# Layer 9's broadcast of C: selection matmuls and PSUM copies in place of DMA broadcasts

**Profiler page.** How to read it: one execution, slowest core, us unless ns; L and a number is a source line. 1 busy time by engine, 2 the same in 40 slices (tenths; PEclk the granted TensorE clock), 3 DMA queues, 4 the chain that set the end, 5 groups by cost and what they waited for, 6 DMA issues and landing times. The chain is left out here.

```text
span 1827.2 us, 29616 instructions
## 1 busy us (share of the span) xinstructions
PE 1644.9 (90%) x9892; PEld 1216.7 (67%) x9908; DVE 1163.4 (64%) x3187; ACT 927.0 (51%) x2344; POOL 686.1 (38%) x870
## 2 busy tenths in 40 slices
PE   7998999899999989866999789887899898999997
PEld 6886677678888864435888546664567554555686
DVE  4455667657777774655555464883455557999866
ACT  3212778445555557742433106641344289999342
POOL 1113212223333341333333244456333225999412
PEclk9999989999999998987999999978999998999999
DMA  6002610275490005015333440002433501111021
GB/s 244 30 30 70 123 29 2 99 243 185 157 295 1 1 23 255 28 42 172 112 112 94 151 163 1 1 22 84 144 101 100 200 19 47 52 47 47 1 71 47
DMA packets 52536, 166.52 MB, mean 91 GB/s; under 512 B 8473, under 2 KB 29721, under 8 KB 48002
## 3 DMA queue, kind: packets, MB, share of 16 engines
q1 hardware_dynamic: 39570, 131.80, 21.5%
q0 software_dynamic: 10080, 24.69, 4.2%
q10 hardware_dynamic: 2736, 8.13, 1.5%
HBM read 135.62 MB, written 64.79 MB: 110 GB/s over the span
## 5 line engine op out<-in xcount | busy, mean ns | idle before, releaser
L201 PE MATMUL ps<-R 128*128 128x512 f32 (+4 forms) x1824 | 321.1, 342 | 19.9 <-ACT AR L1601 9.7
L204 ACT ACTIVATE AR<-AR 128x128 f32<-128x128 f32 (+3 forms) x547 | 267.0, 557 | 132.3 <-DVE AR L218 94.1
L201 PEld LDWEIGHTS ps<-R 128*128 128x128 f32 (+1 forms) x1824 | 256.7, 194 | 70.4 <-issue 14.7
L326 PEld LDWEIGHTS ps<-cf,AR 128*128 128x128 f32 (+1 forms) x1134 | 140.7, 144 | 127.3 <-issue 60.0
L326 PE MATMUL ps<-cf,AR 128*128 128x128 f32 (+1 forms) x1134 | 200.1, 286 | 20.1 <-DVE AR L207 7.0
L201 PE MATMUL ps<-AR 64*128 64x128 f32 (+6 forms) x1374 | 210.3, 323 | 8.4 <-DVE AR L207 4.8
L201 PE MATMUL ps<-W,AR 128*128 128x256 f32 (+3 forms) x1184 | 197.4, 344 | 7.9 <-ACT AR L1619 7.9
L201 PEld LDWEIGHTS ps<-AR 128*128 128x128 f32 (+2 forms) x1374 | 156.8, 188 | 37.5 <-issue 24.0
L201 PEld LDWEIGHTS ps<-W,AR 128*128 128x128 f32 (+2 forms) x1184 | 150.1, 160 | 36.2 <-issue 17.6
L221 DVE TENSOR_TENSOR_SCAN AR<-AR,ps 128x512 f32<-128x512 f32 x128 | 155.6, 1220 | 21.2 <-PE ps L326 7.4
L207 POOL TENSOR_TENSOR AR<-AR,CR 128x512 f32<-128x512 f32 x128 | 162.9, 1277 | 15.7 <-DVE AR L221 13.6
(11 more groups left out here) (283 smaller groups left out, 3007.7 us busy)
## 6 DMA issues: line engine op xcount, KB each, us to landing
xs<-in_zero SPq DMA_DIRECT2D x33, 1060.0 KB, 33.0
Y<-xs SPq DMA_DIRECT2D x110, 132.5 KB
W<-in_wts SPq DMA_DIRECT2D x4, 2048.0 KB, 8.1
CR<-shd SPq DMA_DIRECT2D x32, 256.0 KB, 3.1
W<-in_wts SPq DMA_DIRECT2D x5, 1280.0 KB, 7.4
WL<-in_gl SPq DMA_DIRECT2D x3, 2048.0 KB, 12.2
AR<-in_gs SPq DMA_DIRECT2D x1, 6144.0 KB, 31.5
W<-zs SPq DMA_DIRECT2D x12, 512.0 KB, 6.9
```

What stands on the lines that cost most here:

```text
L201: return self.e.matmul(o, l, r, start=start, stop=stop, skip_group_check=True)
L204: return self.e.activation(o, i, f, bias=bias, scale=scale)
L326: return e.e.transpose(o, i, ident[0:n, 0:n])
```

**Starting point.**

- median of three runs: 1828.98 us (1809.94 to 1831.79)
- profiled execution: 1828.98 us, its span 1827.2 us
- granted TensorE clock, mean: 0.944
- busy over the span: PE 90%, VectorE 64%, ScalarE 51%, GpSimd 38%
- the 128 scans of layer 9: start from 1520.5 to 1693.1 us
- the 32 broadcasts of C: 256 KB each, 3.1 us from issue to landing
- granted clock, 1520 to 1560 us: 0.92
- granted clock, 1560 to 1700 us: 1.00

**Task.**

```python
Bm, Cm, dt = (_rms(Bm), _rms(Cm), _rms(dt))
dt = jax.nn.softplus(dt @ dt_proj_w + dt_proj_b)
...
dA = jnp.exp(dt32[..., None] * A)
dBu = (dt32 * u)[..., None] * Bm.astype(jnp.float32)[:, :, None, :]
C32 = Cm.astype(jnp.float32)
def step(s, inp):
    dA_t, dBu_t, C_t = inp
    s = dA_t * s + dBu_t
    y = jnp.einsum('bdn,bn->bd', s, C_t)
    return (s, y)
...
y = y + u * D_param
y = y * jax.nn.silu(gate)
return y.astype(x.dtype) @ out_proj_w
```

**Modification.** C and B, turned together (32 rows), are split by GpSimd into three bf16 parts that add up to the fp32 value (hi, mid, low), laid on partitions 0 to 31, 32 to 63 and 64 to 95. For each state q, TensorE multiplies a constant selection matrix (bf16, 96 rows, a one in each of three) with these parts: one matmul of 512 columns writes C's row on all 128 partitions of PSUM bank 6. ScalarE (even q) or VectorE (odd q) copies the bank into one of two SBUF buffers, which GpSimd reads as before. The stores to DRAM and the 32 broadcasts are gone. The selection matrices come in with one DMA of 512 KB, issued two layers earlier.

```diff
+                e.e.dma_start(CR[:, 5120:7168].bitcast(U16), A["sel"][:, 5120:7168]).then_inc(s_sel, 16)
...
-            def sp_spread_C(self, e, q):
+            def pe_spread(self, e, q):
                 T, n = self.T, q // 16
-                e.wait_ge(*T.Cstored.at(16 * n + 16))
...
-                e.wait_ge(*T.seen.at(4 * (q - 2)))
-                e.e.dma_start(self.C[q % 3], shd[16 + q % 16, four(n)].partition_broadcast(128)).then_inc(self.C_in(q).sem, 16)
+                e.wait_ge(*T.parts.at(n + 1))
+                e.wait_ge(*T.Ccopied.at((q + 1) // 2))
+                e.wait_ge(*T.Ctaken.at(q // 2))
+                e.wait_ge(s_sel, 16)
+                e.mm(banks[6], sel[0:96, 40 + q % 16, :], self.hi[n][0:96, :], True, True).then_inc(T.spreadC.sem, 1)
...
# TensorE's loop
                         self.pe_inflow(e, i + 1)
                     if i >= 2:
                         self.pe_sum(e, i - 2)
+                    if i % 4 == 1 and i < 124:
+                        self.pe_spread(e, i // 4 + 1)
...
+            def dve_take_C(self, e, q):
+                T = self.T
+                e.wait_ge(*T.spreadC.at(q + 1))
+                e.wait_ge(*T.seen.at(4 * (q - 1)))
+                e.e.tensor_copy(self.C[q % 2], banks[6]).then_inc(T.Ctaken.sem, 1)
...
# VectorE's loop, behind the scan of step i
+                    if i % 8 == 2:
+                        self.dve_take_C(e, i // 4 + 1)
...
+            def act_take_C(self, e, q):
+                T = self.T
+                e.wait_ge(*T.spreadC.at(q + 1))
+                e.wait_ge(*T.seen.at(4 * (q - 1)))
+                e.e.copy(self.C[q % 2], banks[6]).then_inc(T.Ccopied.sem, 1)
...
# ScalarE's loop
                         self.act_inflow(e, q + 1, c)
+                        if c == 2 and q % 2 == 1:
+                            self.act_take_C(e, q + 1)
...
+            def pool_parts(self, e, n):
+                T, hi, mid, r = self.T, self.hi[n], self.mid, self.bcT
+                e.wait_ge(*T.split8.at(4 * n + 4))
+                e.e.tensor_copy(hi[0:32, :], r[0:32, :]).then_inc(e.sem, e.up())
+                e.settle()
+                e.tt(r[0:32, :], r[0:32, :], hi[0:32, :], ALU.subtract).then_inc(e.sem, e.up())
...
+                e.e.tensor_copy(hi[64:96, :], r[0:32, :]).then_inc(T.parts.sem, 1)
+                e.wait_ge(*T.parts.at(n + 1))
...
# GpSimd: the split of the first half goes between the first four and the last four powers
-                for b in range(8):
+                for b in range(4):
+                    self.pool_pow(e, b)
+                self.pool_parts(e, 0)
+                for b in range(4, 8):
                     self.pool_pow(e, b)
...
+                self.pool_parts(e, 1)
...
                 for i in range(128):
                     e.wait_ge(*T.scanned.at(i + 1))
-                    e.wait_ge(*self.C_in(i // 4).at(16 * (i // 12 + 1)))
-                    e.tt(self.H[i % 4], self.H[i % 4], self.C[i // 4 % 3], ALU.mult).then_inc(T.seen.sem, 1)
+                    e.wait_ge(*T.Ccopied.at((i // 4 + 2) // 2))
+                    e.wait_ge(*T.Ctaken.at((i // 4 + 1) // 2))
+                    e.tt(self.H[i % 4], self.H[i % 4], self.C[i // 4 % 2], ALU.mult).then_inc(T.seen.sem, 1)
```

More of the change, by code:

```diff
@@ L112, in constants @@
                 al[:, g, col:col + n] = np.where(ok, v, NEG)
+    sel = np.zeros((128, NSEL, 128), np.float32)
+    f = np.arange(128)
+    for part in range(3):
+        for i in range(24):
+            sel[32 * part + (128 * i + f) // 96, i, f] = 1.0
+        for i in range(32):
+            sel[32 * part + i, 24 + i, f] = 1.0
+        for i in range(25):
+            sel[32 * part + np.minimum((128 * i + f) // 176, 16), 56 + i, f] = 1.0
     rf = np.zeros((128, RFN), np.float32)
@@ L137, in constants @@
     rb8[0, RB8["region"][0]:RB8["region"][1]] = REGION * (32 + ex)
-    return cf, bits(cb), al.reshape(128, 4096), rf, bits(rb), rf8, bits(rb8)
+    return cf, bits(cb), al.reshape(128, 4096), bits(sel.reshape(128, NSEL * 128)), rf, bits(rb), rf8, bits(rb8)
 WIN = (((1, 0, 32, 0), (0, 0, 32, 32)),
@@ L167 @@
           "sprod": "seen", "saturned": "spreadC", "sacopied": "summedup", "sdown": "logged", "sycopied": "xproj",
-          "based": "squared", "spread4": "fed", "Cin2": "spreadC", "gathered4": "gatedout"}
+          "based": "squared", "spread4": "fed", "gathered4": "gatedout"}
 class Signal:
@@ L295, in build @@
         s_own = {n: sem("s_own_" + n) for n in ("pe", "dve", "act", "pool", "sp")}
-        s_x, s_c, s_n, s_y, s_al, s_m, s_out = (sem("s_" + n) for n in ("x", "c", "n", "y", "al", "m", "out"))
+        s_x, s_c, s_n, s_y, s_al, s_sel, s_m, s_out = (sem("s_" + n) for n in ("x", "c", "n", "y", "al", "sel", "m", "out"))
         s_w = [sem(f"s_w{i}") for i in range(3)]
@@ L322, in build @@
         alibi = CR[:, 0:8192].bitcast(F32).rearrange("p (g n) -> p g n", g=8)
+        sel = CR[:, :].rearrange("p (i f) -> p i f", f=128)
         def tp(e, o, i):
@@ L4129, in __init__ @@
                 self.HP = [tail[:, 524 * i:524 * (i + 1)].rearrange("p (b t) -> p b t", b=4) for i in range(3)]
-                self.C = [CR[:, 5120 + 1024 * i:6144 + 1024 * i].bitcast(F32) for i in range(2)] + [tail[:, four(0)]]
+                self.C = [tail[:, four(i)] for i in range(2)]
                 self.D = quarters(tail[:, 1024:1536])
@@ L4134, in __init__ @@
                 self.rm = early.ring(8, 4)
-                self.dT, self.CT = room.take(512), [room.take(512), behind[:, 2048:2560]]
+                self.dT, self.bcT = room.take(512), room.take(512)
+                self.hi = [behind[:, 2048 + 256 * n:2304 + 256 * n].bitcast(BF16) for n in range(2)]
+                self.mid = room.take(512, BF16)
                 self.cw = smc("cw").rearrange("p (c k) -> p c k", c=4)
                 self.T = stage(minusA=1, zeros=1, tapped=1, cleared=1, diagonal=1, made=8, filled=8, raised=6, summed4=2,
-                               silued=8, xproj=8, squared=8, summed=8, pow=8, scaled8=8, turned8=8, split8=8,
+                               silued=8, xproj=8, squared=8, summed=8, pow=8, scaled8=8, turned8=8, split8=8, parts=2,
                                dproj=8, absexp=8, onemore=8, logged=8, fed=8, duturned=8, ducopied=8, inflow=128, xin=128,
-                               decay=128, scanned=128, Cstored=32, Cin0=176, Cin1=176, Cin2=160, seen=128, summedup=128, gate=8,
+                               decay=128, scanned=128, spreadC=32, Ccopied=16, Ctaken=16, seen=128, summedup=128, gate=8,
                                gateraw=4, gated=8, gatedout=8, wout=8)
@@ L4172, in pe_turn_parts @@
                 tp(e, k[:, 160:288], self.dd[b])
-                tp(e, k[0:16, 288:416], self.BC[:, b, 16:32]).then_inc(T.turned8.sem, 1)
+                tp(e, k[0:32, 288:416], self.BC[:, b, :]).then_inc(T.turned8.sem, 1)
             def pe_dproj(self, e, m, k):
@@ L4183, in pe_turn_fed @@
                 pe_turn(e, self.temps[m][:, 1, :], k).then_inc(T.duturned.sem, 1)
[L4185 to L4191, removed]
-            def sp_spread_C(self, e, q):
-                T, n = self.T, q // 16
-                e.wait_ge(*T.Cstored.at(16 * n + 16))
-                if q == 2:
-                    e.wait_ge(*T.raised.at(6))
-                    e.wait_ge(*T.summed4.at(2))
-                e.wait_ge(*T.seen.at(4 * (q - 2)))
-                e.e.dma_start(self.C[q % 3], shd[16 + q % 16, four(n)].partition_broadcast(128)).then_inc(self.C_in(q).sem, 16)
+            def pe_spread(self, e, q):
+                T, n = self.T, q // 16
+                e.wait_ge(*T.parts.at(n + 1))
[3 more added lines that the diff above has]
+                e.mm(banks[6], sel[0:96, 40 + q % 16, :], self.hi[n][0:96, :], True, True).then_inc(T.spreadC.sem, 1)
             def pe_inflow(self, e, i):
@@ L4284, in pe @@
                     self.pe_turn_fed(e, 4 + c, banks[2 + c])
+                e.wait_ge(*T.gated.at(1))
+                self.pe_spread(e, 0)
                 e.wait_ge(*T.ducopied.at(7))
@@ L4433, in act_take_parts @@
                 e.wait_ge(*T.dproj.at(4 * (b // 4)))
+                e.wait_ge(*T.parts.at(b // 4))
                 e.e.copy(self.dT[:, tok(b % 4)], k[:, 160:288])
-                e.e.copy(self.CT[b // 4][0:16, tok(b % 4)], k[0:16, 288:416]).then_inc(T.split8.sem, 1)
+                e.e.copy(self.bcT[0:32, tok(b % 4)], k[0:32, 288:416]).then_inc(T.split8.sem, 1)
             def act_absexp(self, e, m, k):
@@ L4531, in act @@
                 self.act_decay(e, 0)
+                self.act_take_C(e, 0)
                 self.act_decay(e, 1)
@@ L4547, in pool_pow @@
                 e.tt(rm[:, 0:3], rm[:, 0:3], half[:, 0:3], ALU.pow).then_inc(T.pow.sem, 1)
+            def pool_parts(self, e, n):
[4 more added lines that the diff above has]
+                e.tt(r[0:32, :], r[0:32, :], hi[0:32, :], ALU.subtract).then_inc(e.sem, e.up())
+                e.settle()
```

(24 more changed lines are left out.)

**Estimate beforehand.** The prediction took the loop to be bound by engines all nearly full, TensorE without a gap. To 1829 us it added 12.5 us (about 10 for copies, 2 for ScalarE's wait, 0.5 for the first copy): 1841 us, range 1822 to 1856 us.

**Outcome.** Change in run time: +1.1%.

The changed kernel takes 1844.26 us (median of 4 runs, 1835.52 to 1844.9), against 1827.61 us before (also 4 runs): a ratio of 1.0112, 95% interval 1.007 to 1.0155. The medians are 16.7 us apart; the ratio puts it at about 20 us. Its profiled execution took 1837.1 us and has a span of 1835.3 us, only 8.1 us above that of before. The loop alone is the cleaner measure, because the part ahead of it differs from execution to execution: the first scan starts at 1511.64 us here and at 1520.52 us before. From the first scan to the end of the last, the loop took 173.8 us before (1520.52 to 1640.27 + 54.06) and takes 192.9 us now (1511.64 to 1698.30 + 6.21). That is 19.1 us, about the whole measured difference.

A forecast was written before the change was run, and what follows sets the result against it.

The forecast's parts named there:

- 10 us for the copies: In the loop: 16 PSUM copies each on VectorE and ScalarE, overlapping with the matmuls, lengthen it by about 10 us.
- 2 us for ScalarE's wait: In the loop: ScalarE waits in its order for the selection matmul and its next input reaches TensorE late, 2 us.
- 0.5 us for the first copy: The first copy of C's row from PSUM adds about 0.5 us.
- TensorE bounds the loop and has no gap in its stream: In the loop: TensorE is busy 40.00 of 40 us, with 0.43 + 0.86 = 1.29 us for a step.
- removing the broadcasts frees nothing: In the loop: taking the broadcast DMA away frees nothing on the path that sets the end.
- The sign that was read, no wait of GpSimd for a DMA: In the profile before: GpSimd's product waited 8.9 us in all, for scans; no row shows it waiting for the broadcast DMA.
- The selection matmuls: In TensorE's loop stream: 32 matmuls of 512 columns at 0.2 to 0.43 us, 7 to 14 us, overlapping with the copies.
- the reading of VectorE as full: In the loop: VectorE is busy 37.70 of 40 us, with 0.07 us of gap in each step against 10 us of copies.
- The rival that the forecast named: In the loop: small gaps and existing waits take up the copies, time stays at 1829 us; no separate chance given.
- The term for ScalarE waiting in its order and handing its input on late: In the loop: ScalarE waits for the selection matmul and its next input comes late for TensorE, 2 us.
- the splits on GpSimd ahead of the loop hide: Ahead of the loop: GpSimd's split should hide behind ScalarE's work; no time added for it.

**Why the prediction was right in its time and what it had mis-sized.**

The main cause of the slowdown: the loop of 128 steps grew from 173.8 to 192.9 us, 12.2 us of it because ScalarE's in-order copy of the broadcast row waits for the selection matmul and so delays an input that TensorE needs, and 7.0 us because the selection matmuls take TensorE's own time in a stream that had no gap. Moving the copy by one place in ScalarE's order, with the same instructions, brought the loop to 180.6 us; leaving out 30 of the 32 matmuls as well brought it to 173.6 us, 0.2 us below the loop of before.

The forecast was 1841 us, within 1822 to 1856 us, "within 2%"; measured were 1844.26 us. The forecast added 12.5 us to the time before: 10 us for the copies, 2 us for ScalarE's wait, 0.5 us for the first copy. Step by step:

- That TensorE bounds the loop and has no gap in its stream held. The starts of its matmuls show it (0.43 us for turns and 0.86 us for the sum, 1.29 us for a step). The changed kernel's steps grew by what was put into that stream or held it up.
- That removing the broadcasts frees nothing held. With 29 of 32 left out of the kernel before, the loop took 173.9 us. The sign that was read, no wait of GpSimd for a DMA, was enough.
- The selection matmuls were put at 0.2 to 0.43 us each, 7 to 14 us in all, hidden under the copies. They take 0.22 us each and cost 7.0 us, the low end, and nothing hides them. The Trainium skill, on the page "FP8 and Floating Point Precision", section "TensorE Precision Notes", says that a true fp32 matmul makes four passes through the array; a quarter of the 0.86 us of the fp32 sum is 0.215 us, an estimate by that page, and the trace agrees with 0.22 us.
- The 10 us for the copies, the largest term of the sum, was mis-sized: measured is nothing. They cost engine time as forecast (0.67 us on VectorE, 0.58 us on ScalarE). What failed is the reading of VectorE as full, with 0.07 us to spare in each step: that took a busy time of 37.70 of 40 us for the engine's limit. The profile's records of neighbouring scans overlap: they are 1.22 us long, and where nothing held the next scan it started 1.11 us after the last. So VectorE could spare about 0.18 us of each 1.29 us step, 1.4 us in eight steps (an estimate), and a copy needs 0.59 us. With the copies in and the matmuls out, the loop is no longer than before. The rival that the forecast named, that gaps and waits take up the copies, came true for them.
- The 0.5 us for the first copy was mis-sized too: the third scan starts 2.50 us after the first in the kernel before (1523.02 and 1520.52) and in the changed one (1514.14 and 1511.64).
- The term for ScalarE waiting in its order and handing its input on late was put at 2 us and is worth 12.2 us. The mechanism was named rightly and the size was off by six times. It could have been worked out beforehand from the order of instructions and their durations. ScalarE comes to the copy before the matmul is issued. After the matmul it needs 0.58 us for the copy and two activations of about 0.62 us before the input is there, 1.8 us or more. TensorE wants it one step, 1.29 us, after the matmul. That leaves 0.5 us and the time of the signals; measured are 0.77 us (1585.05 against 1584.28) in each of some 15 periods, or 0.82 us by the length of a period (11.64 against 10.82).
- That the splits on GpSimd ahead of the loop hide held: the stretch from the stage's first table load to the first scan is 42.17 us in both traces.

So the time lies in the range partly by luck, with errors against each other: 10.5 us for copies that cost nothing, and in their place 7.0 us for the matmuls and 10.2 us more for the wait than was forecast. The loop's 19.1 us lie above the 12.5 us that were forecast.

The Trainium skill, on the page "PSUM — Partial Sum Buffer", section "Engine vs sequencer instructions", says that the queues of ScalarE, VectorE and GpSimd are strict FIFO, while matmuls keep their program order. The trace agrees: behind ScalarE's waiting copy nothing ran for 1.27 us; with the copy one place later two activations ran ahead of it, and its wait was down to 0.45 us.

What was not tried is an earlier issue of the selection matmul in place of the later copy.

**What to carry to other kernels.**

When work moves from a DMA queue into the compute engines of a full loop, the load is half of the question: for each instruction that is put in, ask at what moment its input is ready, what stands behind it in the same engine's order, and who needs that, and by when. Put a consumer that may wait behind the instructions whose outputs others wait for; one place in the order was worth 12 us here. Read the room of an engine from how soon its next instruction starts where nothing holds it, and not from the length of the records: VectorE looked 94% busy here (37.70 of 40 us) and took a copy of 0.67 us in every eight steps at no cost. TensorE's stream had no gap, and the 30 matmuls put there were paid in full.

**What the runs showed beside this.**

- The part ahead of the loop varies more between executions than the change is worth. In the changed kernel the first scan starts at 1511.64 us, and in the kernel that leaves out only VectorE's copies, which stand behind that point, at 1530.95 us. The granted clock of the stretch from 1050 to 1400 us was 0.91 and 0.89. The loop's own length was the same in both to a tenth of a us, at 192.9 us. A stretch cut at fixed instructions measures such a change better than the whole time.
- The first steps of the loop run at the lower level of TensorE's clock, 1.2 GHz: the granted clock was 0.50 from 1520 to 1525 us in the kernel before and from 1510 to 1515 us in the changed one. It doesn't touch the comparison. From the ninth scan to the 65th, all at 1.00, it took 72.66 us before and 81.48 us in the changed kernel, 75.76 us with the later copy, and 72.66 us with 30 matmuls left out as well. So moving the copy gave back 0.82 us in each of the seven periods, and each of the 14 matmuls in them cost 0.22 us.
- ScalarE is close to being the next limit. With its copy it could do eight steps in about 10.25 us (an estimate: 16 activations at 0.612 us from start to start, by 17 of them in the 10.40 us from 1531.66 to 1542.06 in the kernel without the 30 matmuls, and 0.46 us for the copy), against TensorE's 10.37 us (8 times 1.296). VectorE, at about 9.55 us (8 scans at 1.12 us from start to start, and 0.59 us for the copy), is not. That ScalarE's copies are free is therefore a coincidence of this loop.
